# Two of sixteen groups of source rows from one-hot products in both graph-convolution passes

**Profiler page.** One profiled execution on the slowest core, in us unless ns is written; L12 is line 12 of the kernel. 1 busy time (PEld: TensorE's weight loads), 2 busy tenths in 40 slices (PEclk: granted clock), 3 DMA queues, 4 the chain that ended last, 5 costly groups with the idle time before them and its releaser, 6 DMA issues. The chain is left out here.

```text
span 3401.2 us, 38159 instructions
## 1 busy us (share of the span) xinstructions
PE 1659.7 (49%) x8808; PEld 1441.6 (42%) x8808; DVE 1047.4 (31%) x3138; ACT 591.5 (17%) x1185; POOL 2428.8 (71%) x2548
## 2 busy tenths in 40 slices
PE   4655799999999732222222222234222222222224
PEld 3411689898899722222222222233222222222223
DVE  6666444545444631111111111112111111111113
ACT  3366344544444321000000000001000000000000
POOL 5777777777776357777777777746777777777773
PEclk7555655756555755555555555555555555555555
DMA  5443433434333221111111111112111111111112
GB/s 140 121 114 114 128 94 94 121 95 113 95 93 100 48 57 39 39 39 39 39 39 39 39 39 39 39 38 50 40 39 39 39 39 39 39 39 39 39 39 49
DMA packets 165467, 214.27 MB, mean 63 GB/s; under 512 B 103866, under 2 KB 110494, under 8 KB 165230
## 3 DMA queue, kind: packets, MB, share of 16 engines
q0 software_dynamic: 81744, 133.07, 18.1%
q1 hardware_dynamic: 83502, 79.93, 8.0%
q10 hardware_dynamic: 112, 0.22, 0.0%
HBM read 186.81 MB, written 26.22 MB: 63 GB/s over the span
## 5 line engine op out<-in xcount | busy, mean ns | idle before, releaser
L758 POOL DMA_INDIRECT gathered<-gather_tab,src_stage x2496 | 2391.7, 958 | 890.3 <-issue 754.1
L1147 PE MATMUL bank<-work,gathered 128*96 128x42 f32 x3328 | 614.8, 365 | 1489.1 <-DMA gathered<-gather_tab,src_stage 1484.5
L1147 PEld LDWEIGHTS bank<-work,gathered 128*96 128x96 f32 x3328 | 562.2, 274 | 1542.0 <-issue 1542.0
L1175 DVE TENSOR_TENSOR aggT<-aggT,bank 96x42 f32 x416 | 81.2, 195 | 1689.5 <-PE bank L1147 1689.0
L923 PE MATMUL bank<-w3e,work 128*128 128x96 f32 x1664 | 452.0, 414 | 0.0
L923 PEld LDWEIGHTS bank<-w3e,work 128*128 128x128 f32 x1664 | 403.4, 297 | 48.7 <-issue 42.8
L832 ACT COPY src_stage<-src_cols 128x16 int32 (+1 forms) x143 | 28.7, 201 | 2092.6 <-DMA gathered<-gather_tab,src_stage 2092.6
L933 PE MATMUL bank<-work 128*98 128x42 f32 x1664 | 267.8, 331 | 15.6 <-ACT work L978 15.6
L933 PEld LDWEIGHTS bank<-work 128*98 128x98 f32 x1664 | 265.9, 258 | 16.3 <-ACT work L978 16.3
L922 PE MATMUL bank<-work 127*128 127x96 bf16 x832 | 221.7, 266 | 6.0 <-DMA work<-p_tab 3.9
L978 ACT ACTIVATE work<-work 128x384 f32<-128x384 f32 x208 | 109.1, 525 | 366.8 <-DVE work L1037 366.6
(11 more groups left out here) (153 smaller groups left out, 993.6 us busy)
## 6 DMA issues: line engine op xcount, KB each, us to landing
gathered<-gather_tab,src_stage POOLq DMA_INDIRECT x2496, 2.5
work<-rel_tab SPq DMA_DIRECT2D x52, 512.0 KB
work<-edge_tab SPq DMA_DIRECT2D x104, 144.0 KB
stash_tab<-gathered POOLq DMA_DIRECT2D x13, 768.0 KB, 4.2
gathered<-stash_tab SPq DMA_DIRECT2D x13, 768.0 KB
gather_tab<-rows SPq DMA_DIRECT2D x36, 192.0 KB
work<-p_tab SPq DMA_DIRECT2D x208, 23.6 KB
p_tab<-p_piece SPq DMA_DIRECT2D x12, 288.0 KB, 2.7
```

The source lines that it names most:

```text
L758: pool.indirect_dma_start(k.gathered[:, t, :], None, k.gather_tab, bass.IndirectOffsetOnAxis(ap=k.src_stage[:, t:t + 1], axis=0)).then_inc ...
L1147: ins = pe.matmul(k.bank[q % 2][0:D, 0:W], k.gathered[:, q * TQ + j, :], k.onehot[:, q % 2, j, :], start=(j == 0), stop=(j == TQ - 1))
```

**Starting point.**

| | us |
|---|---|
| profiled execution, own time | 3402.91 |
| its span | 3401.2 |
| GpSimd (POOL) busy | 2428.8 (71%) |
| TensorE products (PE) busy | 1659.7 (49%) |
| TensorE weight loads (PEld) busy | 1441.6 (42%) |
| VectorE (DVE) busy | 1047.4 (31%) |
| ScalarE (ACT) busy | 591.5 (17%) |

**Task.**

```python
N, D, E = 6250, 96, 106250
def gcn_conv(x, row, col, ew, W, b):          # row = source, col = destination of each edge
    h = x @ W
    deg = jax.ops.segment_sum(ew, col, num_segments=n) + 1.0
    dinv = jnp.where(deg > 0, jax.lax.rsqrt(deg), 0.0)
    norm = dinv[row] * ew * dinv[col]
    agg = jax.ops.segment_sum(h[row] * norm[:, None], col, num_segments=n)
    agg = agg + h * (dinv * dinv)[:, None]
    return agg + b
...
h = jax.nn.relu(gcn_conv(x, row, col, edge_weight, W1, b1))
h = jax.nn.relu(gcn_conv(h, row, col, edge_weight, W2, b2))
```

**Change tried.** In both passes the last 2 of the 16 groups of a turn are no longer gathered. At the start of a pass the table, which lies in SBUF as 49 blocks of 128 nodes, is split into three bf16 parts (the value, the rest, and the rest of that). For each of the two groups VectorE writes, block by block, a one-hot matrix of 128 nodes x 512 edges in bf16, from the group's source numbers (brought to all partitions by a DMA and turned to 16-bit integers by ScalarE); TensorE multiplies it, 128 edges at a time, by the three parts of the block (288 columns) and sums over the 49 blocks in PSUM; VectorE adds the three parts and writes the rows into the ring. The blocks are spread over the turn: with each of the 14 gathered groups go 7 blocks, 28 products. The first such group takes its place after the eighth gathered group, the second at the turn's end. VectorE now prepares the first group of the next turn within the last step of a turn.

```diff
+HOT = 2
+NGQ = QR - HOT
+BATCH = 7
+PER_HOT = NGQ // HOT
+
+ORDER = list(range(PER_HOT + 1)) + [NGQ] + list(range(PER_HOT + 1, NGQ)) + [NGQ + 1]
...
+    k.node_cols = sb("node_cols", [P, NB])
+    k.hot_more = sb("hot_more", [P, BATCH, QE], BF16)
+    k.src_land = sb("src_land", [P, HOT, QE], I32)
+    k.src_rows = sb("src_rows", [P, HOT, QE], I16)
...
+    k.parts = view([NB, NS, D], BF16)
+    k.pass_onehot = view([2, TQ, W])
+    k.hot_blocks = (view([BATCH, QE], BF16), k.hot_more)
+    k.mix = k.h
...
-        gather_rows(pool, self.k, self.ring, self.staged, self.seg_done, self.turns, 0)
+        k, ring = self.k, self.ring
+        with pool.Fori(0, NIT) as it:
+            for c in range(RC):
+                quads = self.of_chunk(c)
+                pool.wait_ge(self.staged, it * RC + c + 1)
+                pool.wait_ge(self.seg_done, nth(it * QR + self.place[quads[-1]] - QR))
+                pool.sem_inc(self.turns, 1)
+                for t in range(quads[0] * TQ, (quads[-1] + 1) * TQ):
+                    pool.indirect_dma_start(k.gathered[:, t, :], None, k.gather_tab,
+                                            bass.IndirectOffsetOnAxis(ap=k.src_stage[:, t:t + 1], axis=0))\
+                        .then_inc(ring[t // TQ], 16)
+        for q in self.quads:
+            pool.wait_ge(ring[q], NIT * 16 * TQ)
...
+    def sync(self, sp):
+        k = self.k
+        with sp.Fori(0, NIT) as it:
+            for h in range(HOT):
+                sp.wait_ge(self.src_turned, it * HOT + h + 1)
+                sp.dma_start(k.src_land[:, h, :], k.src_by_quad[ds(it * QR + QR + NGQ + h, 1), :].broadcast_to([P, QE]))\
+                  .then_inc(self.src_landed[h], 16)
...
+        def sources(h):
+            return act.copy(k.src_rows[:, h, :], k.src_land[:, h, :])
...
+                    act.wait_ge(self.part_rows, g + 1)
+                    act.copy(part_of_rows(k, g, 0), rows_in_bank(k, g)).then_inc(self.part0_done, 1)
+                if g > 0:
+                    act.wait_ge(self.rest_done, g)
+                    act.copy(part_of_rows(k, g - 1, 1), rows_in_bank(k, g - 1)).then_inc(self.part1_done, 1)
...
+                if self.hot and c % 2 == 1:
+                    h = c // 2
+                    act.wait_ge(self.src_landed[h], it * 16 + 32)
+                    act.wait_ge(self.blocks_built, it * NGQ + (h + 1) * PER_HOT)
+                    sources(h).then_inc(self.src_turned, 1)
...
+            t = group(g)
+            pe.matmul(part_bank(k, g)[:, 0:len(t) * D], k.ident[:, :],
+                      k.rows[:, t[0]:t[-1] + 1, :].rearrange("p t d -> p (t d)"), start=True, stop=True)\
+              .then_inc(self.part_rows, 1)
...
+        def blocks(it, i):
+
+            h = i // PER_HOT
+            pe.wait_ge(self.blocks_built, it * NGQ + i + 1)
+            for b in range(BATCH):
+                block = i % PER_HOT * BATCH + b
+                for j in range(TQ):
+                    if block == 0:
+                        pe.wait_ge(self.rows_moved, nth((it * HOT + h) * TQ + j - TQ))
+                    ins = pe.matmul(k.bank[2 + j][:, 0:NS * D], k.hot_blocks[i % 2][:, b, j * P:(j + 1) * P],
+                                    k.parts[:, block, :, :].rearrange("p s d -> p (s d)"),
+                                    start=(block == 0), stop=(block == NB - 1))
+            ins.then_inc(self.blocks_used, 1)
...
+        def sums(it, s):
+            n = it * QR + s
+            q = self.order[s]
+            if q in self.quads:
+                pe.wait_ge(self.ring[q], it * (16 * TQ) + 16 * TQ)
+            else:
+                pe.wait_ge(self.rows_moved, nth((it * HOT + q - NGQ) * TQ + TQ - 1))
+            pe.wait_ge(self.onehot_done, nth(n))
+            pe.wait_ge(self.sum_done, nth(n - 2))
+            for j in range(TQ):
+                ins = pe.matmul(k.bank[s % 2][0:D, 0:W], k.gathered[:, q * TQ + j, :], k.pass_onehot[:, s % 2, j, :],
+                                start=(j == 0), stop=(j == TQ - 1))
+            ins.then_inc(self.seg_done, 1)
...
+            for s in range(QR):
+                if self.hot and self.order[s] in self.quads:
+                    blocks(it, self.order[s])
+                sums(it, s)
...
+        def build(it, i):
+            h = i // PER_HOT
+            dve.wait_ge(self.blocks_used, nth(it * NGQ + i - 2))
+            if i % PER_HOT == 0:
+                dve.wait_ge(self.src_turned, it * HOT + h + 1)
+            for b in range(BATCH):
+                block = i % PER_HOT * BATCH + b
+                ins = dve.tensor_scalar(k.hot_blocks[i % 2][:, b, :], k.src_rows[:, h, :], k.node_cols[:, block:block + 1],
+                                        None, ALU.is_equal)
+            ins.then_inc(self.blocks_built, 1)
+
+        def move(it, h):
+
+            dve.wait_ge(self.blocks_used, nth(it * NGQ + (h + 1) * PER_HOT - 1))
+            for j in range(TQ):
+                parts = k.bank[2 + j][:, 0:NS * D].rearrange("p (s d) -> p d s", s=NS)
+                dve.tensor_reduce(k.gathered[:, (NGQ + h) * TQ + j, :], parts, AX.X, ALU.add).then_inc(self.rows_moved, 1)
...
+        def prepare(it, s):
+            it, s = it + s // QR, s % QR
+            q = self.order[s]
+            if self.hot and q in self.quads:
+                build(it, q)
+            spread(it, s)
+            if self.hot and q == PER_HOT:
+                move(it, 0)
+            if self.hot and s == QR - 1:
+                move(it, 1)
...
+            for g in range(NG + 1):
+                if g < NG:
+                    dve.wait_ge(self.part0_done, g + 1)
+                    rows = rows_in_bank(k, g)
+                    dve.tensor_tensor(rows, rows, part_of_rows(k, g, 0), ALU.subtract).then_inc(self.rest_done, 1)
+                if g > 0:
+                    dve.wait_ge(self.part1_done, g)
+                    dve.tensor_tensor(part_of_rows(k, g - 1, 2), rows_in_bank(k, g - 1), part_of_rows(k, g - 1, 1),
+                                      ALU.subtract).then_inc(self.parts_ready, 1)
...
+        def turn(it, last):
+            for s in range(QR):
+                if not last or s + 1 < QR:
+                    prepare(it, s + 1)
+                add_sums(it, s)
+
+        prepare(0, 0)
+        turns_of_quads(dve, turn)
```

More of the change, by code:

```diff
@@ L10 @@
 I32 = mybir.dt.int32
+I16 = mybir.dt.int16
 ds = bass.ds
@@ L48 @@
 assert NPAD >= NROWS
+HOT = 2
+NGQ = QR - HOT
+BATCH = 7
+PER_HOT = NGQ // HOT
+assert BATCH * PER_HOT == NB and NGQ % HOT == 0
+ORDER = list(range(PER_HOT + 1)) + [NGQ] + list(range(PER_HOT + 1, NGQ)) + [NGQ + 1]
 NS = 3
@@ L170, in allocate @@
     at[0] = 0
-    k.mix = view([2, TG, D])
+    k.parts = view([NB, NS, D], BF16)
+    k.pass_onehot = view([2, TQ, W])
+    k.hot_blocks = (view([BATCH, QE], BF16), k.hot_more)
+    k.mix = k.h
     k.bank = [nc.alloc_psum_tensor(f"bank{i}", [P, 512], F32) for i in range(8)]
@@ L415, in _ @@
             link(pool.iota(k.iota[:, :], [[1, W]], 0, 0, allow_small_or_imprecise_dtypes=True))
+            link(pool.iota(k.node_cols[:, :], [[P, NB]], 0, 1, allow_small_or_imprecise_dtypes=True))
             link(pool.iota(k.node_of_row[:, :], [[0, 1]], 0, 1, allow_small_or_imprecise_dtypes=True))
@@ L1093, in __init__ @@
         self.k, self.ring, self.layer = k, ring, layer
+        self.hot = layer is not None
+        self.order = ORDER if self.hot else list(range(QR))
+        self.place = {q: s for s, q in enumerate(self.order)}
+        self.quads = range(NGQ if self.hot else QR)
         (self.staged, self.turns, self.onehot_done, self.seg_done, self.sum_done, self.pick_done, self.own_turned,
-         self.own_done, self.own_biased) = named(nc, k, "staged", "turns", "onehot_done", "seg_done", "sum_done",
-                                                 "pick_done", "own_turned", "own_done", "own_biased")
@@ L1098, in gpsimd @@
-    def gpsimd(self, pool):
-        gather_rows(pool, self.k, self.ring, self.staged, self.seg_done, self.turns, 0)
+         self.own_done, self.own_biased, self.src_turned, self.blocks_built, self.blocks_used, self.rows_moved,
+         self.part_rows, self.part0_done, self.part1_done, self.rest_done, self.parts_ready) = named(
+            nc, k, "staged", "turns", "onehot_done", "seg_done", "sum_done", "pick_done", "own_turned", "own_done",
+            "own_biased", "src_turned", "blocks_built", "blocks_used", "rows_moved", "part_rows", "part0_done",
+            "part1_done", "rest_done", "parts_ready")
@@ new lines, in __init__, with of_chunk @@
+        self.src_landed = named(nc, k, *[f"src_landed{h}" for h in range(HOT)])
+    def of_chunk(self, c):
+        return [q for q in range(c * QC, (c + 1) * QC) if q in self.quads]
+    def gpsimd(self, pool):
+        k, ring = self.k, self.ring
[11 more added lines that the diff above has]
+            pool.wait_ge(ring[q], NIT * 16 * TQ)
@@ new lines, in sync_first @@
+    def sync_first(self, sp):
+        k = self.k
```

(98 more changed lines are left out.)

**After the run.** Run time went down by 7.8%.

The changed kernel takes 3147.79 us (median of 10 runs, 3137.67 to 3183.54), the kernel before 3426.28 us (median of 10, 3398.57 to 3443.8). The ratio is 0.9216, with a 95% interval of 0.917 to 0.9261: 278.5 us or 7.8% less. The profiled execution took 3138.76 us, near the shortest; its span is 3136.9.

The account below looks back on a forecast made before the run. GpSimd's issue of gathers was taken to bound both passes. From 3422 us, 262 us for the gathers removed were subtracted and 25 us for clock falls, table split and last move added: 3185 us, range 3140 to 3330.

Parts of the forecast that it names:

- 104 gathers a pass at 1.26 us, 262 us in all: GpSimd, both passes: 2 of 16 groups fewer saves 104 gathers a pass, 131 us each pass, 262 us over both.
- At the raised clock TensorE fits beside the remaining gathers: 4.4 us for a group's 28 products and sums against 5.04: TensorE, per gathered group: 3.6 us of products plus 0.8 us of sums at full clock, against four gathers' 5.04 us.
- Two steps of the sum: TensorE: 28 products at half clock take about 6.9 us; a whole turn at full clock takes 65 us.
- The clock is mostly raised by the dense products: TensorE in the passes: long dense bf16 stretches mostly raise the clock; it may fall again around the moves, twice a turn.
- VectorE stays near 55 us a turn: VectorE, per turn: 98 operations of 374 ns and its old 14 us stay near 55 us with the moves.
- 25 us in all for falls of the clock, the split of the table and the last move: Whole kernel: an allowance of 25 us added for clock falls around the moves, the table's split and the last move.
- With the clock at half throughout the kernel takes about 4,450 us: Strongest other side, TensorE: 26 turns each last 40 us longer, about 4,450 us; a slower kernel got chance 0.13.

**Why the prediction was right, and where a term was off.**

The prediction forecast 3185 us, with a range of 3140 to 3330; 3147.8 were measured, 8 us above the lower bound. The main cause is the one that it named: GpSimd's issue of gathers sets the length of both passes, and 208 gathers fewer make them shorter. With the removal alone, all added work left out, the two passes fell from 2101.6 to 1844.3 us, 257.3 of the 276.2 us by which the whole change shortened them, and the kernel took 3160.1 us.

- *104 gathers a pass at 1.26 us, 262 us in all.* Right in kind and size: from first to last gather one took 1.264 us before, and 208 times that are 263 us; the removal alone gave 257.
- *At the raised clock TensorE fits beside the remaining gathers: 4.4 us for a group's 28 products and sums against 5.04.* Right; 4.07 us were measured. (Two steps of the sum are slightly off and change nothing: scaled from 3.63 us for 4096 columns, 28 products at half clock come to 7.1 us, not 6.9, and 14 groups at 4.4 us with the two groups' own sums to 63 us a turn, not 65.) The Trainium skill, "TensorE: Matmul & The Clock Gate" (the section "Wait — 56ns, not 53.3ns?"), states that dense products follow one another after N / 2.4 GHz and about 2.5 ns once warm; an estimate by that page is 122.5 ns for 288 columns, and the trace agrees: 28 products started within 3.44 us, 122.9 ns each.
- *The clock is mostly raised by the dense products.* Right: the granted clock was 0.96 and 0.95 over the two passes, after 0.50 before. It fell around the moves, mostly twice a turn, after TensorE had been busy for as little as 1.66 of 4 us, and rose again once the dense products were back.
- *VectorE stays near 55 us a turn.* Too much, without effect: 391 us of busy time in a stretch of 600 are 46 us a turn of 70.
- *25 us in all for falls of the clock, the split of the table and the last move.* This is the step that failed. The term didn't merely come out small, the rest of the sum went the other way. The falls cost the end nothing, because GpSimd runs up to a turn ahead and waited for TensorE for only 2.1 us in the run. The split runs while GpSimd already gathers; the time between the passes fell by 2.3 us, and the time behind the last gather rose by 2.4. Together these are some 2 us in place of 25. And gathers were shorter beside the added work: 951 ns on average instead of 964 without it, 19 us over the passes, by one profiled execution of each. The forecast gain of 237 us became 278.5.
- *With the clock at half throughout the kernel takes about 4,450 us.* The condition didn't arise, and no run shows it. With each product issued twice at the raised clock, nearly as much work for TensorE, the kernel took 4376.9 us. That the two numbers are so near is partly luck: of that kernel's turn of 118 us only 106 are products and sums, the rest gaps at the turn's middle and end. It does show that a TensorE slower than the gathers costs the whole gain and more; that the gain hung on the clock follows from it by argument.

Why gathers became shorter the traces show in part. Most of them keep GpSimd busy for 0.94 to 0.95 us; 220 of 1664 in the two passes before took 1.0 us or more, and 35 of 1456 after. Before the change the long ones all began while VectorE was at an operation that ended 0.18 to 0.29 us into the gather: 224 gathers met such an end, and 220 of them were long; of the other 1440 none was. With the removal alone it was 224 of 225, and 1 of the other 1231. After the change only 64 gathers met such an end, 29 of them long. So the added work went along with VectorE's operations ending at other moments of the gathers. The time that the long gathers took beyond 944 ns each adds up to 24.4 us with the removal alone and to 9.1 with the whole change; that is 15 of the 19 us. Dense products alone, or one-hots alone, beside the reduced gathers also made these meetings few (22 and 61) and the mean gather shorter (947 and 956 ns). The added work run for nothing, beside all the old gathers, brought the mean to 951 ns as well, and the kernel to 0.9917 of the time before. In the kernel before, a copy put between VectorE's two writes of a group's destination one-hot left the mean at 959 ns against 962; it delayed the second write, but ended at the same moment of the long gathers as that write had. That this end is the cause, and not only goes with it, no run shows: none moved it by itself.

**What to carry to other kernels.**

Where one engine's issue sets the pace and another idles at half clock, the idle one can take over a share of the work by a far more expensive method, if that work is dense enough to raise its own clock; price it at both clocks first, since here the products and sums beside each gathered group took 4.1 us of the 5.0 there are at the full clock, and would take about 8 at half, by an estimate that doubles them. Here a ring one turn deep between the two engines turned the falls of the clock from a cost into nothing, as the helper's total stayed under the leader's. Before shifting a third group, read the helper's remaining wait: TensorE waited for gathers for only 2.9 us of a 70 us turn, and with its products doubled the kernel took 1.28 times as long as before the change.

**What the runs showed of the hardware that was not expected.**

- The duration of a gather's issue on GpSimd goes with what VectorE does beside it: before the change 220 of the 224 gathers during which an operation of VectorE, begun before them, ended 0.18 to 0.29 us after their start took 1.0 to 1.11 us, and the other 1440 less than 1.0. The mean was 964 ns with TensorE and VectorE at their old work, 947 with dense bf16 products on TensorE, 956 with more work on VectorE, 951 with both.
- With each product issued twice, the end of a loop turn cost TensorE a gap of 2.9 to 4.7 us that no other engine ended, while the queue that loads instructions moved 229 packets in the two passes; after the change it moved 9, and there was no such gap. Behind a gap of 4.7 us the granted clock was 0.50, and the next 56 products took 8.9 us instead of 7.0.
- An operation of VectorE that compares 512 16-bit integers per partition and writes bf16 took 343 to 345 ns in the median, and seven of them follow one another within 2.2 us, in the median too.
